# X fetched ahead of the next weight unit, other rounds at the layer seam, and saved weight sums split over two pairs

## The diff under test

In the ring, a unit of X that step n forms now comes ahead of weight piece n+1 and its addend (it stood behind them); SyncE issues the loads in that order, and VectorE and ScalarE form and round X before they sum the next weight piece. The sums for Q4 and P7 (T3, T4) were made and saved in the first pair; now the first pair makes them without saving, and the second pair makes them again from their addends and saves them. At the seam, the block differences of the last pair's Y22 and Y12 come two steps later, the fifth raw tile of layer 1 is skipped in its first round (`turn`), and some loads and one PSUM copy are in another order. The very first quarter of X is fetched from ScalarE's queue instead of SyncE's. The LoRA matmuls of a unit come in twos behind the second and fourth 128 columns instead of one behind each.

```diff
     def summed(j, p):
-        return j == 0 and p in (Q5, P6, Q4, P7)
+        return (j == 0 and p in (Q5, P6, Q4, P7)) or (j == 1 and p in (Q4, P7))
+    def saved(j, p):
+        return (j == 0 and p in (Q5, P6)) or (j == 1 and p in (Q4, P7))
     def part_step(j, quarter):
         if j == NP - 1:
-            return unit(j, ENDS[quarter], 3) + (5, 5, 3, 5)[quarter]
+            return unit(j, ENDS[quarter], 3) + (5, 5, 5, 7)[quarter]
     ring = [("w", 0)]
     for n in range(NU):
+        ring.extend(("x", pp, g) for pp, g in fills_at.get(n, ()) if pp % 7 in FORMED)
         if n + 1 < NU:
             ring.append(("w", n + 1))
             if summed(*at[n + 1][:2]):
                 ring.append(("+", n + 1))
-        ring.extend(("x", pp, g) for pp, g in fills_at.get(n, ()) if pp % 7 in FORMED)
...
+        def turn(r):
+            return r if r < NR - 1 else r + 1
...
                 if kind == "w":
                     sp.wait_ge(w_lo_done, n + 1)
-                    if summed(*at[n][:2]):
+                    if saved(*at[n][:2]):
                         wait_saved(sp, n)
...
+                if summed(j, p):
+                    if j == 0 and p in (P6, Q4):
+                        wait_saved(sp, unit(0, Q5 if p == P6 else P6, q))
+                    load_raw(place_of["w", n], (None, None, a11, w0_made[0, v], None, w0_made[1, v], a21)[p])
+                    load_raw(place_of["+", n], (None, None, a21, a22, None, a12, a22)[p])
+                else:
+                    if j > 0 and saved(j - 1, p):
+                        wait_saved(sp, unit(j - 1, p, q))
...
+                    for pp, g in fills_at.get(n - 1, ()):
+                        if pp % 7 in FORMED:
+                            load_xb(pp, g)
                     load_w(n)
-                for pp, g in fills_at.get(n - 1, ()):
-                    if pp % 7 in FORMED:
-                        load_xb(pp, g)
...
+            act.dma_start(xa[0][:, part_of(0)], x_units[0, 0, :, part_of(0)]).then_inc(x_part_loaded[0], 16)
             act.dma_start(ids[0:1, 0:NB], ids_lora).then_inc(ids_loaded, 16)
...
-                if n == h_before(1, 1) + 1:
-                    add_h(1)
-                    lo_h(1)
-                if n + 1 < NU and summed(*at[n + 1][:2]):
-                    sum_w(n + 1)
                 for pp, g in fills_at.get(n, ()):
...
                         lo_x(pp, g)
+                for b in (1, 3):
+                    if n == h_before(b, 1) + 1:
+                        add_h(b)
+                        lo_h(b)
+                if n + 1 < NU and summed(*at[n + 1][:2]):
+                    sum_w(n + 1)
...
-                    if lora:
+                    if lora and m % 2 == 1:
                         t = 8 * j + B_OF[p] + c
-                        if m == 0:
+                        if m == 1:
                             pe.wait_ge(b_hi_done, t + 1)
                             pe.wait_ge(b_lo_done, t + 1)
                             pe.wait_ge(h_lo_done, 2 * (2 * j + (0 if p in (P2, Q3) else 1) + 1))
-                        mm = nc.tensor.matmul(bank, b_rows[t % 2][:, o], h_rows[0 if p in (P2, Q3) else 1][:, :],
-                                              start=False, stop=True, skip_group_check=True)
+                        for w in (m - 1, m):
+                            mm = nc.tensor.matmul(ps[2 * c + m // 2][:, w % 2, :], b_rows[t % 2][:, w * P:(w + 1) * P],
+                                                  h_rows[0 if p in (P2, Q3) else 1][:, :], start=False, stop=True,
+                                                  skip_group_check=True)
```

More of the change, by code:

```diff
@@ L120, in summed @@
     def summed(j, p):
-        return j == 0 and p in (Q5, P6, Q4, P7)
+        return (j == 0 and p in (Q5, P6, Q4, P7)) or (j == 1 and p in (Q4, P7))
+    def saved(j, p):
+        return (j == 0 and p in (Q5, P6)) or (j == 1 and p in (Q4, P7))
     def plus_i(j, p, q):
-        return ORDER[q] in ((0, 0), (1, 1)) and (p in (P1, Q3) or (j == 0 and p in (Q5, P6, P7)))
+        return ORDER[q] in ((0, 0), (1, 1)) and (p in (P1, Q3) or (summed(j, p) and p != Q4))
     def xa_count(pp):
@@ L154, in saves_before @@
         return sum(1 for e in range(place_of["w", n] % 4, place_of["w", n] + 1, 4)
-                   if ring[e][0] == "w" and summed(*at[ring[e][1]][:2]))
+                   if ring[e][0] == "w" and saved(*at[ring[e][1]][:2]))
     def freed_at(e):
@@ L353, in out_part, with n_r_loaded @@
             return out[b, i * SH:(i + 1) * SH, o:o + CW].rearrange("(m p) o -> p m o", p=P)
+        def turn(r):
+            return r if r < NR - 1 else r + 1
+        def n_r_loaded(r):
+            return turn(r) // NR + (0 if turn(r) % NR == NR - 1 else 1)
         def n_r_added(r):
-            return sum(1 for s in range(r % NR, r + 1, NR)
-                       if s % 16 >= 12 or (s % 16 < 8 and s % 4 in (0, 2)))
+            return sum(1 for s in range(r + 1) if turn(s) % NR == turn(r) % NR
+                       and (s % 16 >= 12 or (s % 16 < 8 and s % 4 in (0, 2))))
         block = ctx.enter_context(nc.Block())
@@ L387, in load_w @@
                 a11, a12, a21, a22 = quarter(0, 0, c, g), quarter(0, 1, c, g), quarter(1, 0, c, g), quarter(1, 1, c, g)
-                if j > 0:
-                    if j == 1 and p in (Q5, P6, Q4, P7):
-                        wait_saved(sp, unit(0, p, q))
+                if summed(j, p):
[6 more added lines that the diff above has]
+                        wait_saved(sp, unit(j - 1, p, q))
                     load_raw(place_of["w", n], (a11, a12, w0_made[0, v], w0_made[1, v], a22, w0_made[3, v],
                                                 w0_made[2, v])[p])
[L393 to L398, removed]
             def load_xb(pp, g):
@@ L458, in _ @@
                                      ).then_inc(w_part_loaded[r] if r < LAST else raw_loaded[0], 16)
-                        sp.dma_start(xa[0][:, part_of(r)], x_units[0, 0, :, part_of(r)]
-                                     ).then_inc(x_part_loaded[r] if r < LAST else xa_loaded[0], 16)
                         if r == 0:
                             sp.dma_start(eye[:, :], ident).then_inc(eye_loaded, 16)
+                        else:
+                            sp.dma_start(xa[0][:, part_of(r)], x_units[0, 0, :, part_of(r)]
+                                         ).then_inc(x_part_loaded[r] if r < LAST else xa_loaded[0], 16)
                     load_x(0, 1)
                 else:
+                    for pp, g in fills_at.get(n - 1, ()):
+                        if pp % 7 in FORMED:
+                            load_xb(pp, g)
                     load_w(n)
@@ L488, in load_r @@
                 r = raw_unit(b, p, i)
-                if r >= NR:
-                    d, o = (r - NR) // 16, FROM_RAW[(r - NR) % 16 // 4]
+                if r >= NR - 1 and turn(r) != 2 * NR - 1:
+                    e = turn(r) - NR if turn(r) < 2 * NR - 1 else turn(r) - NR - 1
+                    d, o = e // 16, FROM_RAW[e % 16 // 4]
                     if o == E_P7:
-                        sp.wait_ge(k_lo_done, 28 * d + 4 * o + (r - NR) % 4 + 1)
+                        sp.wait_ge(k_lo_done, 28 * d + 4 * o + e % 4 + 1)
                     else:
-                        sp.wait_ge(t_summed, 12 * d + (r - NR) % 16 + 1)
+                        sp.wait_ge(t_summed, 12 * d + e % 16 + 1)
                 elif r < 2:
@@ L503, in load_r @@
                 k, h = {E_P1: (0, 0), E_Q3: (1, 1), E_P2: (1, 0), E_P7: (0, 1)}[p]
-                sp.dma_start(k_raw[r % NR][:, :], w1_unit(weight, k, h, i)).then_inc(r_loaded[r % NR], 16)
+                sp.dma_start(k_raw[turn(r) % NR][:, :], w1_unit(weight, k, h, i)).then_inc(r_loaded[turn(r) % NR], 16)
             def load_t(b, i, weight):
@@ L548, in _ @@
             keep_y(NP - 1, Y12, 0)
+            load_r(0, E_Q3, 0, weight)
             load_r(0, E_Q3, 1, weight)
-            load_r(0, E_Q3, 2, weight)
             load_y(0, E_Q5)
@@ L554, in _ @@
             keep_y(NP - 1, Y12, 1)
+            load_r(0, E_Q3, 2, weight)
             load_r(0, E_Q3, 3, weight)
+            load_y(0, E_Q3)
             store_parts(NP - 1, Y22)
-            load_r(0, E_Q3, 0, weight)
-            load_y(0, E_Q3)
             store_parts(NP - 1, Y12)
@@ L675, in add_i @@
                 r = raw_unit(b, p, i)
-                pool.wait_ge(r_loaded[r % NR], 16 * (r // NR + 1))
-                pool.dma_start(diagonal(k_raw[r % NR]), ident.unsqueeze(1).broadcast_to([P, UK, P]), accum_op=ALU.add
-                               ).then_inc(r_added[r % NR], 16)
+                pool.wait_ge(r_loaded[turn(r) % NR], 16 * n_r_loaded(r))
+                pool.dma_start(diagonal(k_raw[turn(r) % NR]), ident.unsqueeze(1).broadcast_to([P, UK, P]), accum_op=ALU.add
+                               ).then_inc(r_added[turn(r) % NR], 16)
             def add_b22(b, i, weight):
                 r = raw_unit(b, E_P7, i)
```

(33 more changed lines are left out.)

## The program it belongs to

```python
# x: (8, 512, 2048) f32; base_weight (2048, 2048); weight (8, 2048, 2048)
result = einsum('bsd,od->bso', x, base_weight) + base_bias
h = einsum('bsd,brd->bsr', x, lora_A_w[id_lora])            # rank 16
x = x + result + einsum('bsr,bor->bso', h, lora_B_w[id_lora])
x = x + einsum('bsi,boi->bso', x, weight[id_weight])
```

## Where the time went without the edit

| what | before |
|---|---|
| device time, median of 3 | 2570.91 us (2570.32 to 2573.62) |
| profiled execution, its own time | 2572.33 us |
| its span | 2570.7 us |
| PE busy | 2533.7 us (99%), 11136 matmuls |
| VectorE busy | 1656.3 us (64%) |
| ScalarE busy | 971.3 us (38%) |
| GpSimd busy | 162.6 us (6%) |
| HBM read / written | 489.76 MB / 109.05 MB |

### One profiled run, no edit

The page is one execution under the profiler, slowest core; times in us unless marked ns, Lnnn a source line. Parts: engine busy times, 40 slices in busy tenths (PEclk is TensorE's granted clock), DMA queues, the critical chain, the costliest instruction groups (busy, mean ns, idle before and its releaser), DMA issues.

```text
span 2570.7 us, 26669 instructions
## 1 busy us (share of the span) xinstructions
PE 2533.7 (99%) x11136; PEld 2093.1 (81%) x11136; DVE 1656.3 (64%) x970; ACT 971.3 (38%) x631; POOL 162.6 (6%) x165
## 2 busy tenths in 40 slices
PE   8989899999999999999999999999999999999999
PEld 7878688888888888888887888888888888888887
DVE  4556655555555555456568777777767776776774
ACT  4232123322233223323225454544545445453542
POOL 0001000010000000000000101001010010101000
PEclk9999999999999999999999999999999999999999
DMA  7678984656645565556568876949687695967854
GB/s 258 240 296 280 330 300 158 221 206 212 210 179 204 207 211 190 199 185 227 182 242 285 269 251 210 337 148 332 207 241 267 191 346 166 301 222 234 290 180 131
DMA packets 134523, 600.59 MB, mean 234 GB/s; under 512 B 15748, under 2 KB 33284, under 8 KB 82436
## 3 DMA queue, kind: packets, MB, share of 16 engines
q1 hardware_dynamic: 103664, 529.64, 56.5%
q0 software_dynamic: 30592, 69.24, 12.4%
q10 hardware_dynamic: 148, 0.01, 0.0%
HBM read 489.76 MB, written 109.05 MB: 233 GB/s over the span
## 4 chain that ended last, share of the span: by engine, by line
PE 92%; DVE 4%; DMA 3%; ACT 1%; issue 0%; SPq 0%; POOL 0%; DVEq 0%; POOLq 0%; ACTq 0%
PE ps L1308 15%; PE ps L1311 15%; PE ps L1310 15%; PE ps L1215 14%; PE ps L1216 14%; PE ps L1217 14%; PE ps L1225 1%; DMA raw<-in_x_units 1%; PE ps L1169 1%; PE ps L1168 1%; DMA y_parts<-t 1%; DVE w_lo L906 0%; DVE xa L925 0%; DVE h_rows L954 0%; DMA w_made<-raw 0%
## 5 line engine op out<-in xcount | busy, mean ns | idle before, releaser
L1215 PE MATMUL ps<-x_hi,w_hi 128*128 128x512 f32 x1776 | 692.9, 390 | 18.0 <-DVE x_lo L930 17.9
L1308 PE MATMUL ps<-w_hi,yc_hi 128*128 128x512 f32 x1792 | 697.3, 389 | 4.3 <-DVE w_lo L1093 3.5
L1311 PE MATMUL ps<-w_hi,yc_lo 128*128 128x512 f32 x1792 | 697.1, 389 | 0.0
L1310 PE MATMUL ps<-w_lo,yc_hi 128*128 128x512 f32 x1792 | 697.1, 389 | 0.0
L1217 PE MATMUL ps<-x_hi,w_lo 128*128 128x512 f32 x1776 | 692.4, 390 | 0.0
L1216 PE MATMUL ps<-x_lo,w_hi 128*128 128x512 f32 x1776 | 692.4, 390 | 0.0
L906 DVE TENSOR_TENSOR w_lo<-raw,w_hi 128x2048 fp32r<-128x2048 f32 x111 | 254.2, 2291 | 295.1 <-ACT w_hi L718 294.9
L718 ACT CAST w_hi<-raw 128x2048 fp32r<-128x2048 f32 x111 | 212.1, 1913 | 531.6 <-PE ps L1217 277.4
L1215 PEld LDWEIGHTS ps<-x_hi,w_hi 128*128 128x128 f32 x1776 | 334.4, 188 | 88.4 <-ACT w_hi L718 11.2
L1308 PEld LDWEIGHTS ps<-w_hi,yc_hi 128*128 128x128 f32 x1792 | 336.3, 188 | 75.2 <-issue 4.3
L1311 PEld LDWEIGHTS ps<-w_hi,yc_lo 128*128 128x128 f32 x1792 | 336.3, 188 | 70.0
(11 more groups left out here) (78 smaller groups left out, 1466.6 us busy)
## 6 DMA issues: line engine op xcount, KB each, us to landing
k_raw<-in_weight_units SPq DMA_DIRECT2D x76, 1024.0 KB, 7.3
raw<-in_base_units SPq DMA_DIRECT2D x71, 1024.0 KB, 6.9
raw<-w_made SPq DMA_DIRECT2D x56, 1024.0 KB, 5.1
y_in<-y_parts SPq DMA_DIRECT2D x112, 512.0 KB, 6.7
raw<-in_weight_units SPq DMA_DIRECT2D x52, 1024.0 KB, 6.5
xa<-in_x_units SPq DMA_DIRECT2D x39, 1024.0 KB, 6.9
raw<-in_x_units SPq DMA_DIRECT2D x32, 1024.0 KB, 6.8
T<-in_weight_units SPq DMA_DIRECT2D x32, 1024.0 KB, 11.2
```

What stands on the lines that cost most here:

```text
L1215: nc.tensor.matmul(bank, wh[:, r, o], xh[:, r, :], start=first, stop=False, skip_group_check=True)
L1308: nc.tensor.matmul(bank, yh[:, k, s], kh[:, r, :], start=(starts and r == 0), stop=False, skip_group_check=True)
L1310: nc.tensor.matmul(bank, yh[:, k, s], kl[:, r, :], start=False, stop=False, skip_group_check=True)
L1311: mm = nc.tensor.matmul(bank, yl[:, k, s], kh[:, r, :], start=False, stop=(stops and r == UK - 1), skip_group_check=True)
```

## A guess before measuring

The prediction took TensorE to bound the kernel, so only its starvation could be saved. Its terms, 13.9 + 2 + 2.5 + 1.5 - 2 = 17.9 us, gave 2553 us, range 2542 to 2567.

## Timing with the edit

Faster: a run takes 1.2% less time than it did.

| what | after | before, timed beside it |
|---|---|---|
| device time, median | 2540.86 us (2540.67 to 2541.45, 4 runs) | 2572.26 us (2570.32 to 2575.28, 4 runs) |
| ratio | 0.9877, 95% interval 0.986 to 0.9894 | |
| span of the profiled execution | 2538.9 us | 2570.7 us |

What follows compares the result with a forecast made beforehand.

Steps and rivals of the forecast that it cites:

- TensorE's two waits for X: In the first pair, the largest removable waits of TensorE, 7.1 and 10.8 us, each followed by a lower granted clock.
- the loop of store and load: In Q5 and P6: a slot frees only after a store of about 10.3 us and a load of 6.0 us.
- the first wait: X in Q5 and P6 of pair one: probably moves partly to a later weight unit; 2 of 8.9 us won.
- the second X wait: X in Q4 and P7 of pair one: gone since the saves vanish there, 10.8 + 3.1 = 13.9 us.
- the way to slower: Pair two: saving stalls Q4 and P7 as it stalled both halves of pair one, about 2576 us; slower 0.08.
- The 2 us charged for a stall in the second pair: Pair two: eight more loads, sums and stores fit the room on DMA and VectorE; a small stall costs 2 us.
- The LoRA order: Eight LoRA matmuls that wait 1.8 us for h: the new order should give 1.5 us.
- The seam: Start of layer 1, where TensorE waits 3.5 us for VectorE: the change should give 2.5 us.
- the first loads: Kernel start: the other start of these loads was counted as nothing.

## Looking back

### Why the prediction had the direction right and the size wrong

**What made the kernel faster.** X is loaded, formed and rounded ahead of the next weight piece. With that alone the kernel took 2549.79 us instead of 2571.65, so it gives 21.9 us of the 30.8 that lie between those 2571.65 us and the changed kernel's 2540.86. TensorE's two waits for X, 7.1 and 10.8 us, are gone with it. Those 17.9 us leave 4 us for the slower matmuls that had followed the waits, by difference. The prediction named these waits and this remedy; that step held.

**The step that failed: the loop of store and load, "not the order alone, limits the ring".** The prediction priced one turn of a ring slot at a store of 10.3 us and a load of 6.0 us, and so let the first wait move partly to a later weight piece, with only 2 of 8.9 us won. But with every store still in place, X ahead alone removed both waits, and TensorE waited for no weight piece of the first two pairs instead. The stores were no shorter: SyncE's queue even waited 77.4 us for them from 85 to 175 us (60.3 before). What changed is who stands behind them. In the kernel before, X was loaded behind two weight loads, and ahead of TensorE's two waits SyncE had waited 13.8 and 16.8 us for a store on behalf of those; with X ahead the same X loads went out at 142.55 and 282.42 us instead of 158.32 and 308.40. The turn of a slot became shorter as well. VectorE works in order; while it waited for X, the `w_lo` (the rest left by rounding) of a weight piece already summed stood behind X, and until that `w_lo` its slot could not be filled again. In one turn `w_lo` began 16.2 us after the sum (101.25 to 117.43 us); with X ahead it was 5.7 us (107.42 to 113.07). The queue's waits for `w_lo` fell from 11.5 to 1.1 us. How the 21.9 us divide between the order of the loads and the order on VectorE and ScalarE was not measured. The Trainium skill's page "DMA: Bandwidth & Descriptors", section "Anatomy of one DMA — SWDGE (gpsimd) path", says that a DMA's semaphore wait is taken on the sequencer that issues it, not in the DMA engines. The trace agrees: those waits are listed on SyncE's own queue, and X's load behind them went out only when they had ended, at 158.32 us.

**The saves of Q4 and P7.** The prediction counted the second X wait as gone because its stores vanish. It did go, but not for that reason, so this term came out by luck. With only these saves moved to the second pair, X still behind the weights, that wait stayed at 7.7 us, a new one of 9.6 us came in the second pair, and the kernel took 2583.25 us, 0.4% slower than before. This is the way to slower that the prediction named. In the changed kernel it does not occur: the second pair makes the same saves, X comes ahead, and TensorE waits for nothing there. With X ahead and the saves put back in the first pair the time was 2541.73 us (2540.76 to 2542.93), which overlaps the changed kernel's 2540.67 to 2541.45. The 2 us charged for a stall in the second pair were not spent.

**The LoRA order.** Booked at 1.5 of the 1.8 us listed; putting the old order back, one LoRA matmul behind each 128 columns, cost 4.3 us. The term was mis-sized because the listed idle time leaves out that matmuls overlap when the stream is not broken: the trace models one at 0.39 us, and they start 0.23 us apart. The Trainium skill's page "TensorE: Matmul & The Clock Gate", section "Step-by-step: what each phase is for", tells that a matmul's drain is hidden behind the next one's fill only in a back-to-back stream. The trace agrees: starts that lie 0.23 us apart in the stream lay 0.61 us apart across a wait listed as 0.23.

**The seam and the first loads.** Not run alone. If the parts add up, what is left of the 30.8 us after 21.9 for X, 4.3 for LoRA and 0.9 for the saves is 3.7 us. The trace shows TensorE's waits at the seam (3.5 us for `w_lo` and 0.8 us for issue) gone, and the first wait at 8.6 us where it was 8.5; so the 3.7 us are put down to the seam, booked at 2.5, by difference only.

**The sum.** 17.9 us were forecast and 30.8 measured. Of the 12.9 us between, 6.0 belong to the order of X (15.9 forecast for both X waits, 21.9 measured), 2.9 to the saves and the second pair (-2 forecast, 0.9 measured, which the spread of the runs does not tell from nothing), 2.8 to LoRA and 1.2 to the seam.

### What to carry to other kernels

Where several streams share one ring of buffers and in-order engines, order them by when the consumer needs them: an operand that stands last waits for all that the others wait for, and on an in-order engine it can hold up the release of their buffers too. So a stall behind slow stores can go with the stores as slow as before, when the waits fall on operands that are needed later. To price a change of order, follow one buffer through its whole turn (landing, sum, rounding, release) and see which step waits for another stream; adding the longest store to the longest load is not such a turn. And price a broken matmul stream by the distance of starts, not by the idle time that the list of waits shows.

### What the runs showed of the hardware

- With the old LoRA order put back into the changed kernel, a wait of TensorE that the profile lists as 0.23 us cost 0.51 us by the starts, at a granted clock of 1.00; eight such waits lengthened the kernel by 4.3 us.
- The matmul clock fell to the lower of its two levels (1.2 GHz) after the waits of 7.15 and 10.8 us: the starts behind them lay 0.43 us apart instead of 0.23, at the latter in the kernel before up to 328.66 us, when the wait had ended at 322.98. The granted clock was 0.50 from 173 to 175 and from 323 to 328 us, and 1.00 from 160 to 164, before the first of them. After a wait of 2.12 us at the seam, in the kernel with the order of X alone, the next starts lay 0.22 to 0.31 us apart: it stayed at the upper level (2.4 GHz), with a granted clock of 1.00 from 1340.1 to 1345 us.
- VectorE and DMA had room for the doubled sums: 8.4 MB more reads and 18.7 us more VectorE work (1656.3 to 1675.0 us) in the changed kernel cost TensorE nothing once X came in time.
